# Gate stage of a vision-text MoE layer: token lists by one-hot products, rows gathered by the expert stage

### Which function is being tuned?

```python
h2 = _layernorm(x, ln2_g, ln2_b)
t = h2.reshape(-1, d)
logits = t @ gate_w.T + gate_b
top_val, top_idx = jax.lax.top_k(logits, TOPK)
score = jax.nn.softmax(top_val, axis=-1)
cw = jnp.zeros((T, E), t.dtype).at[jnp.arange(T)[:, None], top_idx].add(score)
out = jnp.zeros_like(t)
for e in range(E):
    he = jax.nn.gelu(t @ w1[e].T + b1[e], approximate=False)
    ye = he @ w2[e].T + b2[e]
    out = out + cw[:, e:e + 1] * ye
return x + out.reshape(b, n, d)
```

### Which lines change?

- `dispatch` stores the normalized rows in token order with plain DMAs (two a group) in `z_scratch`, 256 floats a row. For each of a group's 8 entries VectorE makes three bf16 one-hots (two over 128 lanes, one over up to 288 list columns), and TensorE multiplies them into two PSUM banks, the token lists (`enlist`, 16 matmuls a group, two groups behind).
- ScalarE normalizes (`normalize`), GpSimd adds the residual (`total`); TensorE reads `x_all` directly; loops are unrolled.
- `plan` moves to the end of `dispatch`; it forms `list_from` (source rows) and `list_to` (result rows) instead of filling the queues' ends.
- `experts`: GpSimd gathers a tile's rows from `z_scratch` by two indirect DMAs, beside the scatters of results. Three buffers hold rows and places, as before. `combine` moves to the end of this block.

The diff, cut to its core:

```diff
 def dispatch(...):
+                def column_hots(g, part):
...
+                    for i in part:
+                        at = q[b][:, i // 2, i % 2:i % 2 + 1]
+                        dve.tensor_scalar(tile_lane[b][:, i, :], lanes[:, :], at, entry[:, 4 * g + i // 2, i % 2:i % 2 + 1],
+                                          ALU.is_equal, ALU.mult).then_inc(lane_done, 1)
+                        dve.tensor_scalar(row_lane[b][:, i, :], lanes[:, :], at, lane,
+                                          ALU.is_equal, ALU.mult).then_inc(lane_done, 1)
+                        dve.tensor_scalar(by_expert(hot_col[b][:, i, :])[:, :, 0:width(g)], by_expert(columns[:, :])[:, :, 0:width(g)],
+                                          cf[:, i // 2, i % 2:i % 2 + 1], None, ALU.is_equal).then_inc(col_done, 1)
...
+                for g in range(1, GROUPS):
+                    add(g)
+                    if g > 1:
+                        earlier(g - 1)
+                    statistics(g)
+                    if g > 1:
+                        column_hots(g - 2, range(4))
+                    moments(g)
+                    if g > 1:
+                        column_hots(g - 2, range(4, 6))
+                    variance(g)
+                    if g > 1:
+                        column_hots(g - 2, range(6, 8))
+                    inverse(g)
+                    logit(g - 1)
+                    center(g)
+                    choose(g - 1)
+                    slots(g - 1)
+                    split_slots(g - 1)
...
+                def enlist(g):
...
+                        pe.matmul(by_expert(tile_list[:, 0:LIST])[:, :, 0:width(g)], tile_lane[b][:, i, :], hot, start=False, stop=final)
+                        mm = pe.matmul(by_expert(row_list[:, 0:LIST])[:, :, 0:width(g)], row_lane[b][:, i, :], hot, start=False, stop=final)
 def experts(...):
...
-                    rows = queue_d[bass.ds(row, SLOTS), :].rearrange("(t p) c -> p t c", p=P)
-                    sp.dma_start(xr[k][:, :, 0:QUEUED], rows).then_inc(x_in[k], 16)
-                    sp.dma_start(xr[k][:, :, QUEUED:], rows[:, :, 1 + P:QUEUED]).then_inc(x_in[k], 16)
...
             @block.gpsimd
             def _(pool):
+                def gather(t):
+                    b = t % 3
+                    at = pool.value_load(table[0:1, 1, t:t + 1], min_val=0, max_val=LIST_ALL - SUB)
                     if t > 2:
+                        pool.wait_ge(t_done, t - 2)
+                        pool.wait_ge(x_in[b], 32 * (t // 3))
                         pool.wait_ge(stored[(t - 3) % 2], 16 * SUB * ((t - 3) // 2 + 1))
-                    pool.tensor_copy(place[t % 3][:, :], xr[t % 3][:, :, 0]).then_inc(place_done, 1)
+                    pool.tensor_copy(source[b][:, :], list_from[:, bass.ds(at, SUB)]).then_inc(source_done, 1)
+                    pool.tensor_copy(place[b][:, :], list_to[:, bass.ds(at, SUB)]).then_inc(place_done, 1)
+                    pool.wait_ge(source_done, t + 1)
+                    for j in range(SUB):
+                        pool.indirect_dma_start(xr[b][:, j, :], None, z_d,
+                                                bass.IndirectOffsetOnAxis(source[b][:, j:j + 1], 0)).then_inc(x_in[b], 16)
+
+                def scatter(t):
                     pool.wait_ge(place_done, t + 1)
                     for j in range(SUB):
                         pool.wait_ge(y_done, SUB * t + j + 1)
                         pool.indirect_dma_start(y_d, bass.IndirectOffsetOnAxis(place[t % 3][:, j:j + 1], 0),
...
+                for t in range(3):
+                    gather(t)
+                for t in range(MOE_TILES):
+                    if t > 0:
+                        scatter(t - 1)
+                    if t > 0 and t + 2 < MOE_TILES:
+                        gather(t + 2)
+                scatter(LAST)
+                all_stored(pool)
```

More of the change, by code:

```diff
@@ L1406, in fill_queues @@
[L1406 to L1415 removed]
+        row_part = m.sb("row_part", [P, LIST])
@@ new lines, in dispatch @@
+        entry_no = m.sb("entry_no", [P, LIST])
+        empty = m.sb("empty", [P, LIST])
+        late = m.sb("late", [P, LIST])
+        acc = [m.psum(f"acc{k}", [P, 512]) for k in range(3)]
+        ta = m.psum("ta", [P, 512])
+        tb = m.psum("tb", [P, 512])
+        lg_rk = m.psum("lg_rk", [P, 512])
+        tile_list = m.psum("tile_list", [P, 512])
+        row_list = m.psum("row_list", [P, 512])
+        w_in, const_in, gate_in = m.sem("w_in"), m.sem("const_in"), m.sem("gate_in")
+        N_CONST, N_GATE = 3, 8
@@ new lines, in dispatch @@
+        (acc_done, xp_done, sum_done, z_done, t_done, z_out, lg_done, lg_out, top, pick, mb_done, seen_done, rank_done,
+         place, q_done, col_done, lane_done, list_done, prep, zero_done) = (m.sem(x) for x in (
+             "acc_done", "xp_done", "sum_done", "z_done", "t_done", "z_out", "lg_done", "lg_out", "top", "pick", "mb_done",
+             "seen_done", "rank_done", "place", "q_done", "col_done", "lane_done", "list_done", "prep", "zero_done"))
+        stat_done, mv_done, eps_done, inv_done, rstd_done, shift_done = (
+            m.sem(x) for x in ("stat_done", "mv_done", "eps_done", "inv_done", "rstd_done", "shift_done"))
@@ L1417, in plan, with width, by_expert @@
+        diff_done, ex_done, part_done, step = (m.sem(x) for x in ("diff_done", "ex_done", "part_done", "step"))
+        hk_in = [m.sem(f"hk_in{k}") for k in range(2)]
+        z_sent = [m.sem(f"z_sent{k}") for k in range(2)]
+        LAST = GROUPS - 1
+        def width(g):
+            return 4 * g + 4
+        def by_expert(x):
+            return x.rearrange("p (e c) -> p e c", c=SPAN)
         with nc.Block() as block:
@@ new lines, in _ @@
+                sp.dma_start(gate_a[:, :], d["gate_wT"][0:P, :]).then_inc(gate_in, 16)
+                sp.dma_start(gate_c[:, :], d["gate_wT"][P:C, :]).then_inc(gate_in, 16)
+                keep_rows(0)
+                keep_rows(1)
+                for g in range(GROUPS):
+                    b = g % 2
+                    sp.wait_ge(z_done, 4 * g + 4)
+                    rows = z_d[512 * g:512 * g + 512, :].rearrange("(t p) c -> p t c", p=P)
+                    sp.dma_start(rows[:, :, 0:C], z[b][:, :, :]).then_inc(z_sent[b], 16)
+                    sp.dma_start(rows[:, :, C:2 * P], z[b][:, :, P:C]).then_inc(z_sent[b], 16)
+                    if g + 2 < GROUPS:
+                        keep_rows(g + 2)
@@ new lines, in _, with total @@
+                sp.wait_ge(z_sent[0], 32 * (GROUPS // 2 + 1))
+                sp.wait_ge(z_sent[1], 32 * (GROUPS // 2))
+            @block.gpsimd
+            def _(pool):
+                pool.memset(ones[:, :], 1.0).then_inc(prep, 1)
+                pool.memset(zero[:, :], 0.0).then_inc(zero_done, 1)
+                pool.wait_ge(const_in, 16 * N_CONST)
+                def total(g):
+                    b = g % 2
+                    pool.wait_ge(hk_in[b], 16 * (g // 2 + 1))
+                    pool.wait_ge(xp_done, 4 * g + 4)
+                    pool.tensor_tensor(h[:, 4 * g:4 * g + 4, :], hk[b][:, :, :], xp[b][:, :, :], ALU.add).then_inc(sum_done, 1)
+                for g in range(GROUPS):
+                    total(g)
@@ new lines, in statistics, with moments @@
+                def statistics(g):
+                    if g > 0:
+                        dve.wait_ge(mv_done, 4 * g)
+                    for k in range(4):
+                        dve.wait_ge(xp_done, 4 * g + k + 1)
+                        dve.bn_stats(stats[:, k, :], xp[g % 2][:, k, :]).then_inc(stat_done, 1)
+                def moments(g):
+                    if g > 1:
+                        dve.wait_ge(shift_done, g - 1)
+                    for k in range(4):
+                        dve.wait_ge(stat_done, 4 * g + k + 1)
+                        dve.bn_aggr(mv[g % 2][:, k, :], stats[:, k, :]).then_inc(mv_done, 1)
@@ new lines, in column_hots @@
+                def column_hots(g, part):
+                    b = g % 2
+                    dve.wait_ge(place, 4 * g + 4)
+                    dve.wait_ge(q_done, g + 1)
+                    dve.wait_ge(prep, 4)
+                    if g > 1:
+                        dve.wait_ge(list_done, g - 1)
+                    for i in part:
[6 more added lines that the diff above has]
+                                          cf[:, i // 2, i % 2:i % 2 + 1], None, ALU.is_equal).then_inc(col_done, 1)
@@ new lines, in earlier, with logit @@
+                def earlier(g):
+                    dve.wait_ge(mb_done, g)
+                    if g > 1:
+                        dve.wait_ge(rank_done, g - 1)
+                    with nc.allow_low_precision(reason="counts up to 36 are exact"):
+                        dve.tensor_reduce(seen[:, :], mb[:, 0:4 * g, :].rearrange("p k e -> p e k"), AX_X, ALU.add).then_inc(seen_done, 1)
+                def logit(g):
+                    dve.wait_ge(lg_done, g + 1)
```

(265 more changed lines are left out.)

525 lines of the change are left out of this document (141 added, 384 removed).

### What does the profiler show before the change?

One profiled execution on the slowest core, in us unless ns is written; L12 is line 12 of the kernel. 1 busy time (PEld: TensorE's weight loads), 2 busy tenths in 40 slices (PEclk: granted clock), 3 DMA queues, 4 the chain that ended last, 5 costly groups with the idle time before them and its releaser, 6 DMA issues. The chain is left out here.

```text
span 1316.7 us, 30498 instructions
## 1 busy us (share of the span) xinstructions
PE 1064.4 (81%) x10432; PEld 951.6 (72%) x10432; DVE 785.6 (60%) x2523; ACT 648.9 (49%) x1338; POOL 445.1 (34%) x581
## 2 busy tenths in 40 slices
PE   5746899999997669999999678830699999999960
PEld 5735787887776557788887567720699999999960
DVE  5456487678775865777777556632444444444427
ACT  0131476577764726777776412210555566656520
POOL 5714666566630042222222036660022222222220
PEclk8967999799997879999999866555799999999985
DMA  9932666666551274666555144324678888888819
GB/s 257 172 79 75 165 159 158 141 147 144 142 111 45 73 171 113 150 137 148 135 135 133 27 126 138 114 80 101 205 243 241 239 243 251 241 247 238 241 64 309
DMA packets 144145, 208.62 MB, mean 158 GB/s; under 512 B 39610, under 2 KB 107322, under 8 KB 143868
## 3 DMA queue, kind: packets, MB, share of 16 engines
q1 hardware_dynamic: 131356, 186.63, 54.9%
q0 software_dynamic: 9024, 18.53, 5.2%
q10 hardware_dynamic: 3616, 1.55, 0.5%
HBM read 144.22 MB, written 55.34 MB: 152 GB/s over the span
## 5 line engine op out<-in xcount | busy, mean ns | idle before, releaser
L708 DVE TENSOR_REDUCE qkv_w_mt_ps<-qkv_w_s_ps 69x6 f32<-69x414 f32 x256 | 150.7, 590 | 126.5 <-PE qkv_w_s_ps L820 126.5
L1683 PE MATMUL moe_down<-moe_w,moe_ht 128*128 128x192 f32 x1008 | 170.6, 327 | 0.0
L1570 POOL DMA_INDIRECT y_scratch<-moe_y,moe_place x84 | 80.8, 962 | 265.3 <-DVE moe_y L1637 247.9
L608 ACT ACTIVATE qkv_w_qs<-qkv_w_mt_ps,qkv_w_parity 24x414 fp32r<-24x414 f32 x256 | 139.9, 593 | 55.4 <-PE qkv_w_mt_ps L844 49.3
L820 PE MATMUL qkv_w_s_ps<-qkv_w_ks,qkv_w_qs 96*69 96x140 f32 x1536 | 159.1, 241 | 5.5 <-DMA qkv_w_ks<-parts_scratch 4.9
L1683 PEld LDWEIGHTS moe_down<-moe_w,moe_ht 128*128 128x128 f32 x1008 | 162.9, 191 | 0.0
L1602 ACT ACTIVATE moe_ht<-moe_up,moe_b 128x256 f32<-128x256 f32 x252 | 105.1, 472 | 110.8 <-PE moe_up L1674 108.5
L820 PEld LDWEIGHTS qkv_w_s_ps<-qkv_w_ks,qkv_w_qs 96*69 96x69 f32 x1536 | 122.0, 142 | 33.4 <-DMA qkv_w_ks<-parts_scratch 4.9
L625 ACT ACTIVATE qkv_w_pt<-qkv_w_st_ps 69x414 f32<-69x414 f32 x256 | 128.0, 512 | 13.0 <-PE qkv_w_st_ps L853 9.9
L1617 DVE TENSOR_TENSOR moe_lo<-moe_raw,moe_hi 128x768 fp32r<-128x768 f32 x42 | 40.2, 958 | 154.3 <-ACT moe_hi L1584 154.3
L853 PE MATMUL qkv_w_st_ps<-qkv_w_qs,qkv_w_ks 128*69 128x140 f32 x768 | 102.0, 242 | 24.2 <-ACT qkv_w_qs L608 23.9
(11 more groups left out here) (235 smaller groups left out, 2602.2 us busy)
## 6 DMA issues: line engine op xcount, KB each, us to landing
moe_w<-w2T_dram SPq DMA_DIRECT2D x42, 576.0 KB, 4.0
qkv_w_qs<-parts_scratch SPq DMA_DIRECT2D x192, 105.0 KB, 4.6
qkv_w_ks<-parts_scratch SPq DMA_DIRECT2D x96, 210.0 KB, 5.3
moe_raw<-w1T_dram SPq DMA_DIRECT2D x42, 384.0 KB
moe_raw<-w1T_dram SPq DMA_DIRECT2D x84, 192.0 KB
parts_scratch<-qkv_w_high SPq DMA_DIRECT2D x32, 420.0 KB, 2.5
parts_scratch<-qkv_w_low SPq DMA_DIRECT2D x32, 420.0 KB, 3.0
moe_xr<-queue_scratch SPq DMA_DIRECT2D x42, 193.0 KB, 2.6
```

The costliest lines, as they stand in the source:

```text
L608: act.activation(qs[c % 3][PARTS:PARTS + 2 * HEADS, x, :, PITCH * b:PITCH * b + SEQ], mt_ps[PARTS:PARTS + 2 * HEADS, 0:SEQ].unsqueeze(1).t ...
L708: dve.tensor_reduce(nm[b2][:, 6 * half:6 * half + 6], s_ps[half][0:SEQ, 0:6 * PITCH].rearrange("p (h t) -> p h t", t=PITCH)[:, :, 0:SEQ], ...
L1570: pool.indirect_dma_start(y_d, bass.IndirectOffsetOnAxis(place[t % 3][:, j:j + 1], 0), y[k][:, j, :], None).then_inc(stored[k], 16)
L1683: mm = pe.matmul(down[j % 2][:, 0:C], ht[k][:, s, P * j:P * j + P], w2[t % 3][:, s, :], start=(s == 0), stop=(s == 5))
```

### How fast was the old version?

| what | value |
|---|---|
| median of 3 runs | 1325.79 us (1319.27 to 1326.78) |
| the profiled execution, by the same clock as the runs | 1318.35 us |
| its span in the profile | 1316.7 us |
| mean granted TensorE clock, share of full speed | 0.881 |
| TensorE matmul busy | 1064.4 us (81%) |
| VectorE busy | 785.6 us (60%) |
| ScalarE busy | 648.9 us (49%) |
| GpSimd busy | 445.1 us (34%) |

### What happened to the run time?

The edit cost 27.6% of the run time.

The changed kernel takes 1688.51 us (median of 4 runs, 1684.02 to 1692.55), the kernel before 1322.98 us beside it: 1.276 times as long, 95% interval 1.271 to 1.282. The profiled execution's span is 1686.4 us, against 1316.7 us.

What follows compares the result with a forecast made beforehand. The prediction took the expert stage to be bound by TensorE, about 8.0 us a tile. 1325.8 - 46 + 234 us (39 tiles times 6 us) gave 1514 us; it predicted 1510 us, 8 times in 10 between 1420 and 1620.

Steps and rivals of the forecast that it cites:

- The direction: Whole kernel: slower by over 1%, given a chance of 0.93.
- this ring: Expert loop: gather(t+2) waits until scatter(t-1) has landed, so a tile takes 12.3 to 13.8 us against 8.0.
- its landing about 1.5 us: Expert loop: the second scatter of a result lands in about 1.5 us, read from 849.47 + 0.97 to 851.90.
- The clock: Expert loop: with TensorE idle a third of the time the clock may fall, as at 0.79 elsewhere, lengthening `fall`.
- The 14 us: Expert loop: time taken for a tile, from 12.3 to 13.8 us plus a possibly lower clock.
- The saving outside the loop: Ahead of the experts about 40 us less, at the end some 6 us more saved: 46 us off.
- The strongest way to the other side: Expert loop: gathers arrive before transposes want them, only the 46 us show, about 1280 us; faster by over 1%: 0.05.

### Why the direction held and the size did not

**The main cause.** The change made the loading of a tile's rows depend on the result of the tile three before. GpSimd issues the scatter of a result first, waits for it to land, because scatter and gather share a place buffer, and then gathers; TensorE needs those rows one `rise` (a tile's first product) after the result, ahead of the next `fall` (a tile's second product). A turn of that ring takes 17.85 us where a tile took 8.0 us. With the gather issued ahead of the scatter and six place buffers instead of three, the same gathers and scatters took 1290.77 us, against 1688.51 us for the change and about 1323 us for the kernel before.

**The direction** was forecast from this ring and held. **The size** (1510 us, 1420 to 1620) did not. The step that failed is the term "its landing about 1.5 us" in the sum of a turn. The terms against the turn from 1210.36 to 1228.21 us:

| link | forecast | measured |
|---|---|---|
| transposes | 0.5 us | 0.9 us |
| `fall` | 4.1 us | 5.9 us |
| result and second scatter | 1.6 us | 1.65 us |
| landing of the scatter | 1.5 us | 4.5 us |
| copies | 0.6 us | 0.8 us |
| two gathers issued | 2.5 us | 2.3 us |
| landing of the gather | 1.5 to 3 us | 1.85 us |
| turn | 12.3 to 13.8, taken as 14 us | 17.85 us |

- *The landing* was read off the gate stage, where no weights move. In the expert stage the result that releases the scatter also releases the next weights, 1.3 MB onto the same 16 DMA engines, and after a scatter GpSimd waited 4.8 us on average (186.4 us in 39 waits). Part of this could be seen even before the change: times from issue to landing of the expert stage's scatters in the kernel before (minimum, median, maximum),

```profile
DMA to landing us min/median/max: 2.3/4.1/5.3
```

  of which the scatter's own instruction is 0.96 us, so 3.1 us are left at the median. With the weight loads left out of the changed kernel the wait fell to 1.7 us on average, and the kernel took 1606.21 us, 82 us less and inside the forecast range. So a value from a stage without the burst had been put in as the likely one. 3.0 us on 39 tiles is 117 us, the largest part of the 174 us between 1514 and 1688 us; the run gave back less than that, as GpSimd's copies and gathers took 0.9 us longer a turn in it.
- *The clock* was foreseen in kind: the granted clock in the loop is 0.79, the very figure taken from another stretch, a mix of its two levels (1.2 and 2.4 GHz). `fall` grew from 4.1 to 5.9 us (24 matmuls, mean 416 ns, against 326 ns at a clock of 0.99 with the gather first). The 14 us held only 0.2 to 1.7 us for this. The clock followed the waiting: with the ring open it is 0.99 again.
- *The saving outside the loop* was put at 46 us and measured as 28 us (20.7 ahead of the loop, 6.9 behind it). The gate loop did not get shorter: a group takes 13.1 us (median), against 12.2 us before. From 777 to 877 us VectorE is now busy 84 us (64 before) and TensorE 84 us (76 before); which of the two sets the pace was not tested. Groups of VectorE in the changed kernel in that stretch (busy us, mean ns, idle us before them):

```profile
L1280 DVE TENSOR_SCALAR disp_tile_lane<-disp_lanes,disp_q,disp_small 128x128 bf16<-128x128 bf16 x64 | 22.3, 349 | 0.0
L1282 DVE TENSOR_SCALAR disp_row_lane<-disp_lanes,disp_q,disp_small 128x128 bf16<-128x128 bf16 x64 | 19.3, 302 | 0.0
L1284 DVE TENSOR_SCALAR disp_hot_col<-disp_columns,disp_cf 128x32 bf16<-128x32 bf16 (+7 forms) x64 | 15.8, 247 | 0.0
```

  The one-hots are 57 of VectorE's 84 us, more than what ScalarE and GpSimd took off, and VectorE never waits ahead of them. What was won came from behind the gate loop: from 877 to 895 us the kernel before ran nothing but GpSimd's last scatters, and that stretch is gone. There is also one barrier less, and constants are already loaded; what these two brought was not measured.
- *The strongest way to the other side* (about 1280 us if gathers arrive in time) priced the unhurt kernel well: 1290.77 us with the gather first.

What stays open: with neither the landing wait nor the weight loads the kernel took 1477.38 us, still 187 us above the one with the gather first. That this is the ring's other links is read from its trace (a turn of 13.0 us), not tested. The clock was not varied by itself, and each kernel but the changed one and the one with the gather first was measured once.

### What carries over to other kernels?

When loads and stores share one in-order queue, write down for each load which result stands ahead of it; a load that follows a store of a fresh result closes a ring, and its whole latency lands on every turn. Issue the loads for later tiles first, and give the indices as many buffers as the longest user needs, not as many as the rows. Price a DMA's landing in the stage where it will run, and look at what the same event releases beside it: a burst of prefetches triggered by the result delays exactly the small transfer that the ring waits for.

### What did the runs show of the hardware?

- A 128-row indirect DMA lands 2.4 us (scatter) and 3.1 us (gather) after its issue with the weight loads left out (medians, DMA share 0.10 to 0.13). Among 1.3 MB of weight loads GpSimd was let go 5.5 us after a scatter's issue (1217.82 to 1223.29 us in the changed kernel), and a gather landed after 6.8 us (median, landing wait taken away), although the mean share is only about 0.4. The mean share does not tell: in the gate stage of the kernel before it is 0.40 too (777 to 877 us), and its scatters land after 2.5 us (median). The Trainium skill says in "DMA: Bandwidth & Descriptors", section "Issuing engines are not separate DMA queues", that DMAs issued by different engines run on the same 16 DMA engines and interleave; that SyncE's weight loads hold up GpSimd's gathers (6.8 us with them, 3.1 us without) agrees.
- The 0.98 us that the trace shows for a scatter end long before its data are there: in the changed kernel GpSimd was let go 4.5 us later. The Trainium skill says the same in "Perfetto Trace Analysis", section "DMA Instruction — SWDGE (GPSIMD)": the shown end is that of writing descriptors; this trace agrees.
- GpSimd's copy of 2 elements took 0.85 us instead of 0.18 us where VectorE's 0.96 us subtraction ran beside it (they start at 1214.38 and 1214.23 us in the run without weight loads; mean 785 ns there, 183 ns in the changed kernel, where the two did not meet). Only the coincidence is shown.
